# A graph layer with attention and experts: edges in groups of 256 run backwards, 15 of 25 node tiles are dispatched early, and expert tiles go between the remaining edges

## The edit

Groups have 256 edges (196 of them, in a ring of 16) and run from the highest target to the lowest. In the first 25 groups one tile of keys goes beside each; values are not made for every tile: the keys are multiplied with xn itself, and the value weights are applied once to that product. In groups 25 to 84 two tiles go through queries and MLP per round of four groups, from the highest tile down. At groups 45, 57 and 75 five finished node tiles each (20 to 24, 15 to 19, 10 to 14) are stored, normalised, gated, ranked and scattered. From group 88 on there are 27 steps: an expert tile of the rows sent so far, with four groups of edges between its two layers. After the last group the ten tiles left are dispatched five at a time, one set after the other, and the remaining expert tiles run as before. All eight experts are visited twice, with their weights loaded again. The diff, cut to the parts that set the order of the work:

```diff
-GT = 4
-HALF = GT // 2
+GT = 2
...
-SLOTS = 6
-ROUNDS = NG // SLOTS
-TAIL = NG % SLOTS
-LAG = 2
-GP = (ROUNDS + 1) * SLOTS
+GP = NG
+SL = 16
...
+BLK = 4
+KEYS = NT
+ROUNDS = -(-NT // 2)
+EARLY = 88
+STEPS = (NG - EARLY) // BLK
+
+
+DISPATCH = ((4, 45, 50, 54, 56, 60), (3, 57, 62, 66, 68, 72), (2, 75, 78, 82, 84, 90))
+EARLY_D = len(DISPATCH)
...
-
-            sp.wait_ge(counts_ready, 2)
+            sp.dma_start(slot_dram[PAD_ROW:PAD_ROW + P, :], padrows[:, :]).then_inc(out_started, 16)
+            for d, (g, *_) in enumerate(DISPATCH):
+                sp.wait_ge(settled, d + 1)
+                sp.dma_start(out_v[:, g * LG:(g + 1) * LG, :], acc[:, g * LG:(g + 1) * LG, :]).then_inc(out_stored, 16)
+
+            def load_tile(row, n, seg):
+                sp.wait_ge(tile_turned[seg], n + ONE)
+                sp.wait_ge(meta_ready[seg], n + ONE)
+                sp.dma_start(xin, slot_dram[bass.ds(row, P), :]).then_inc(tile_loaded[seg], 16)
+                sp.wait_ge(tile_loaded[seg], 16 * n + 16)
+                alone(sp)
+
+            sp.wait_ge(out_started, 32)
+            sp.wait_ge(rows_sent, 16 * 2 * LG * EARLY_D)
+            sp.wait_ge(plan_ready, 1)
+            for n in range(STEPS):
+                load_tile(sp.value_load(steprow[0:1, n:n + 1], min_val=0, max_val=PAD_ROW), n, 0)
+            load_tile(PAD_ROW, STEPS, 0)
...
+            def add(n):
+                pool.wait_ge(result_ready[0], n + 1 + ONE)
+                if n:
+
+                    pool.wait_ge(added[0], 16 * n)
+                pool.indirect_dma_start(
+                    out=out[:, :], out_offset=bass.IndirectOffsetOnAxis(ap=toki[:, n % 2:n % 2 + 1], axis=0),
+                    in_=yo[:, n % 2, :], in_offset=None, compute_op=ALU.add).then_inc(added[0], 16)
+
+            for q in range(NG):
+                if q >= SL:
+
+                    pool.wait_ge(groups_used, q - SL + 2)
+                for j in range(GT):
+                    c = column(q) + j
+                    pool.indirect_dma_start(
+                        out=ring[:, q % SL, j, :], out_offset=None, in_=y_dram[:, :],
+                        in_offset=bass.IndirectOffsetOnAxis(ap=idx[:, c:c + 1], axis=0))\
+                        .then_inc(gathered[q % SL], 16)
+                for d, (_, window, _, _, _, sent) in enumerate(DISPATCH):
+                    if q == window + 2:
+                        deviation(d)
+                    if q == sent:
+                        scatter(d)
+                if q == EARLY:
+                    pool.wait_ge(out_started, 32)
+                    pool.wait_ge(out_stored, 16 * EARLY_D)
+                n, r = divmod(q - EARLY - LEAD, BLK)
...
+            def edges(k, slot):
+
+                b = 2 * (BLK - 1 - k)
+                with pe.Fori(pe.snap(bounds[b], min_val=0, max_val=NT - 1),
+                             pe.snap(bounds[b + 1], min_val=1, max_val=NT)):
+                    p = pe.snap(pair, min_val=0, max_val=NG * NT)
+
+                    pe.wait_ge(pair_added, p + ONE)
+                    for j in range(GT):
+                        pe.wait_ge(onehot_ready, p * GT + (j + 1))
+                        mm = pe.matmul(banks[:, bass.ds(p % 2, 1), 0:C], oh[:, k % 2, j, :],
+                                       ring[:, slot, j, :] if isinstance(slot, int) else
+                                       ring[:, bass.ds(slot, 1), j, :].rearrange("p o c -> p (o c)"),
+                                       start=(j == 0), stop=(j == GT - 1))
+                        mm.then_inc((onehot_used, pair_done)[j], 1)
+                    pe.reg_add(pair, pair, 1)
+
+            def group(q):
+                if q % BLK == 0:
+                    load_bounds(2 * (NG - BLK - q))
+                edges(q % BLK, q % SL)
+
+            def keys(t):
+                if t >= 2:
+                    pe.wait_ge(k_ready, t - 1)
                 for c in range(CC):
-                    last = pe.matmul(p5[:, :], kvx[:, c, :], wkvT[:, c, :], start=(c == 0), stop=(c == CC - 1))
-                last.then_inc(kv_made, 1)
-
-            def keys_summed(t):
-                pe.wait_ge(k_ready, t + (1 + ONE))
-                pe.wait_ge(v_ready, t + (1 + ONE))
+                    last = pe.matmul(k_banks[t % 2][:, 0:C], xnT[:, t, c, :], wkvT[:, c, 0:C],
+                                     start=(c == 0), stop=(c == CC - 1))
+                last.then_inc(k_made, 1)
+
...
+            for i in range(ROUNDS + 2):
+                for s in range(BLK):
+                    q = KEYS + BLK * i + s
+                    group(q)
+                    if i == 0 and s == 0:
...
+                    if s == 0 and i < ROUNDS:
+                        attended(i)
+                    if s == 0 and 1 <= i <= ROUNDS:
+                        for d, (_, _, turns, _, ranked, _) in enumerate(DISPATCH):
+                            if q == turns + 3:
...
+                    if s == 2 and i + 1 < ROUNDS:
+                        query(i + 1)
+                    if s == 3 and 1 <= i <= ROUNDS:
+                        mix_y(i - 1)
+                    for d, (_, _, turns, gated, ranked, _) in enumerate(DISPATCH):
+                        if turns <= q < turns + 3:
+                            rows_turn(d, q - turns)
+                        if q == gated:
+                            gate(d)
+                        if q == ranked:
+                            rank(d, with_total=(d == EARLY_D - 1))
+            for q in range(KEYS + BLK * (ROUNDS + 2), EARLY):
+                group(q)
+
+
+            def turn(n, seg):
+                pe.wait_ge(tile_loaded[seg], 16 * n + 16)
+                for c in range(CC):
+                    last = pe.transpose(in_bank[:, c * P:(c + 1) * P], xin[:, c * P:(c + 1) * P], ident[:, :])
...
+                with pe.Fori(0, pe.snap(cnt, min_val=1, max_val=NT + STEPS)):
                     n = pe.snap(k, min_val=0, max_val=X * NT)
-                    pe.wait_ge(tileT_ready, n + 1)
-                    pe.wait_ge(act_ready, n * MC + ONE)
+                    pe.wait_ge(tileT_ready[seg], n + 1)
+                    pe.wait_ge(act_ready[seg], n * MC + ONE)
                     for m in range(MC):
                         if m >= 4:
-                            pe.wait_ge(act_ready, n * MC + (m - 3 + ONE))
+                            pe.wait_ge(act_ready[seg], n * MC + (m - 3 + ONE))
                         for c in range(CC):
-                            mm = pe.matmul(hbank[m % 4][:, m // 4 * P:m // 4 * P + P], w1[:, c, m * P:(m + 1) * P],
+                            mm = pe.matmul(up_banks[m % 4][:, m // 4 * P:m // 4 * P + P], w1[:, c, m * P:(m + 1) * P],
                                            xeT[:, c, :], start=(c == 0), stop=(c == CC - 1))
-                        mm.then_inc(up_made, 1)
-                    turn_tile(n + 1)
-                    pe.wait_ge(result_ready, n + ONE)
+                        mm.then_inc(up_made[seg], 1)
+                    if seg == 0:
+                        load_bounds(pe.snap(first, min_val=0, max_val=2 * (NG - BLK)))
+                        at = pe.snap(pe.snap(slot, min_val=0, max_val=NG // BLK) % (SL // BLK), min_val=0,
+                                     max_val=SL // BLK - 1)
+                        edges(0, at * BLK)
+                        edges(1, at * BLK + 1)
+                    turn(n + 1, seg)
+                    if seg == 0:
+                        edges(2, at * BLK + 2)
+                        edges(3, at * BLK + 3)
+                        pe.reg_add(slot, slot, 1)
+                        pe.reg_add(first, first, -2 * BLK)
+                    pe.wait_ge(result_ready[seg], n + ONE)
                     for m in range(MC):
-                        pe.wait_ge(act_ready, n * MC + (m + 1 + ONE))
-                        mm = pe.matmul(pg[:, 2, 0:C], h[:, m, :], w2[:, m, :], start=(m == 0), stop=(m == MC - 1))
-                    mm.then_inc(down_made, 1)
+                        pe.wait_ge(act_ready[seg], n * MC + (m + 1 + ONE))
+                        mm = pe.matmul(down_bank[:, 0:C], h[:, m, :], w2[:, m, :], start=(m == 0), stop=(m == MC - 1))
+                    mm.then_inc(down_made[seg], 1)
...
+            def late_dispatch(d, b):
+                for k in range(3):
+                    rows_turn(d, k, b)
+                gate(d)
+                rank(d)
+            late_dispatch(EARLY_D, EARLY_D % 2)
+            pe.load(cnt, latei[0:1, 0:1])
+            with pe.Fori(0, pe.snap(cnt, min_val=1, max_val=NT // LG - 1)) as i:
+                pe.wait_ge(placed, i + (EARLY_D + 1))
+                alone(pe)
+                late_dispatch(i + (EARLY_D + 1), EARLY_D % 2 ^ 1)
...
+            def edges(q):
+                if q % BLK == 0:
+                    dve.load(bounds, ranges[0:1, 2 * (NG - BLK - q):2 * (NG - q)])
+                dve.wait_ge(gathered[q % SL], 16 * GT * (q // SL + 1))
+                alone(dve)
```

(183 more changed lines are left out.)

1299 lines of the change are left out of this document (665 added, 634 removed).

## The computation

```python
xn = layernorm(x)
# 1. edges, relation r, block-diagonal weights: out[v] = sum over edges u->v of w_e * (xn[u] @ W[r])
# 2. linear attention over all nodes (8 heads), then an MLP
q, k, v = split(xn @ Wqkv.T); q = elu(q) + 1; k = elu(k) + 1
kv = k.T @ v per head; ksum = k.sum over nodes
t = (q @ kv) / (q . ksum + 1e-6)
x1 = layer_norm(t + xn) * ln1_g + ln1_b
mix = layer_norm(gelu(x1 @ W1.T + b1) @ W2.T + b2 + x1) * ln2_g + ln2_b
x = x + edges + mix
# 3. eight experts, the best two of each row
xf = layernorm(x)
top_w, top_i = top_k(xf @ Wg + bg, 2); top_w = softmax(top_w)
out = x + sum over the two chosen e of top_w * (gelu(xf @ eW1[e] + eb1[e]) @ eW2[e] + eb2[e])
```

## Baseline

| | us |
|---|---|
| median of three executions | 1112.06 (1111.72 to 1112.3) |
| profiled execution, its time | 1109.44 |
| its span | 1107.7 |

### Its profile

How to read it: one execution, slowest core, us unless ns; L and a number is a source line. 1 busy time by engine, 2 the same in 40 slices (tenths; PEclk the granted TensorE clock), 3 DMA queues, 4 the chain that set the end, 5 groups by cost and what they waited for, 6 DMA issues and landing times.

```text
span 1107.7 us, 20864 instructions
## 1 busy us (share of the span) xinstructions
PE 921.8 (83%) x5084; PEld 752.9 (68%) x5085; DVE 510.6 (46%) x1797; ACT 350.9 (32%) x806; POOL 550.2 (50%) x582
## 2 busy tenths in 40 slices
PE   4883999877878677887887851999999999999995
PEld 2441655556656565665665751999999999999994
DVE  4751444446667666677777660222222222222221
ACT  2441222213212222222123630334334333443332
POOL 4453777777777777777772574122122212222121
PEclk9999999999899999999999555999999999999998
DMA  8889333333333333333331563232342432422221
GB/s 305 344 335 313 109 105 104 104 104 104 105 104 105 105 104 104 104 104 104 102 105 54 212 222 122 35 105 41 111 109 38 136 88 34 112 36 38 38 34 24
DMA packets 54490, 129.17 MB, mean 117 GB/s; under 512 B 11102, under 2 KB 34142, under 8 KB 49024
## 3 DMA queue, kind: packets, MB, share of 16 engines
q0 software_dynamic: 29200, 65.38, 23.3%
q1 hardware_dynamic: 22128, 44.63, 11.6%
q10 hardware_dynamic: 3136, 18.86, 4.5%
HBM read 84.69 MB, written 44.15 MB: 116 GB/s over the span
## 4 chain that ended last, share of the span: by engine, by line
PE 46%; POOL 28%; issue 14%; DVE 6%; DMA 2%; ACT 2%; DVEq 1%; ACTq 1%; SPq 0%; POOLq 0%
POOL arena L395 27%; PE banks L894 17%; PE banks L887 17%; PE banks L651 4%; PE banks L756 2%; PE banks L641 1%; PE banks L865 1%; DMA ln2b<-in_vecs 1%; DVE st L913 1%; DVE oh L1017 1%; PE banks L836 1%; ACT xnT L439 1%; PE banks L719 0%; DVE arena L1047 0%; SPq L298 0%
## 5 line engine op out<-in xcount | busy, mean ns | idle before, releaser
L395 POOL DMA_INDIRECT arena<-rel_messages,idx x392 | 374.4, 955 | 130.5 <-issue 130.5
L756 PE MATMUL banks<-arena,oh 128*128 128x256 f32 x976 | 248.9, 400 | 84.6 <-DVE oh L1017 39.2
L756 PEld LDWEIGHTS banks<-arena,oh 128*128 128x128 f32 x976 | 182.6, 195 | 150.8 <-issue 129.1
L422 POOL DMA_INDIRECT out<-arena,toki x55 | 85.5, 1554 | 330.5 <-DVEq L1304 324.1
L614 ACT ACTIVATE arena<-banks,eb1T 128x128 f32<-128x128 f32 x440 | 159.8, 368 | 270.3 <-PE banks L887 241.5
L1017 DVE TENSOR_SCALAR oh<-iota,dstf,ew 128x128 f32 x488 | 140.5, 361 | 111.2 <-PE banks L756 59.4
L887 PE MATMUL banks<-arena,xn 128*128 128x128 f32 x992 | 118.4, 277 | 2.4 <-ACT arena L614 1.7
L887 PEld LDWEIGHTS banks<-arena,xn 128*128 128x128 f32 x992 | 117.1, 194 | 4.8 <-ACT arena L614 2.3
L894 PE MATMUL banks<-xn,arena 128*128 128x256 f32 x496 | 112.2, 379 | 0.0
L894 PEld LDWEIGHTS banks<-xn,arena 128*128 128x128 f32 x496 | 91.8, 190 | 11.2
L887 PE MATMUL banks<-arena,xnT 128*128 128x128 f32 x768 | 90.7, 275 | 1.0 <-ACT arena L614 1.0
(11 more groups left out here) (138 smaller groups left out, 945.3 us busy)
## 6 DMA issues: line engine op xcount, KB each, us to landing
rel_messages<-arena SPq DMA_DIRECT2D x24, 1024.0 KB, 4.5
xn<-in_ew ACTq DMA_DIRECT2D x8, 1024.0 KB, 6.0
xnT<-in_ew ACTq DMA_DIRECT2D x8, 1024.0 KB, 7.0
arena<-expert_rows SPq DMA_DIRECT2D x56, 132.0 KB
arena<-rel_messages,idx POOLq DMA_INDIRECT x392, 2.8
out<-acc SPq DMA_DIRECT2D x1, 3200.0 KB, 14.3
acc<-in_x SPq DMA_DIRECT2D x1, 1280.0 KB, 14.6
acc<-in_x SPq DMA_DIRECT2D x1, 1152.0 KB, 8.6
```

What stands on the lines that cost most here:

```text
L395: pool.indirect_dma_start(out=ring[:, s, j, :], out_offset=None, in_=y_dram[:, :], in_offset=bass.IndirectOffsetOnAxis(ap=idx[:, c:c + 1], ...
L422: pool.indirect_dma_start(out=out[:, :], out_offset=bass.IndirectOffsetOnAxis(ap=toki[:, 0:1], axis=0), in_=yo, in_offset=None, compute_op ...
L756: mm = pe.matmul(pg[:, bass.ds(p % 4, 1), 0:C], oh[:, s % 2, j, :], ring[:, s, j, :], start=(j == 0), stop=(j == GT - 1))
```

## Timing with the edit

The kernel now needs 10.0% more time.

The kernel after takes 1223.07 us (median of 4, 1221.19 to 1225.54) against 1112.18 us (1111.72 to 1113.11): a ratio of 1.0997 with a 95% interval of 1.0974 to 1.102, so 111 us slower. The profiled execution took 1224.16 us, its span is 1222.4 us. Executions of the kernel before beside them lie between 1110.03 and 1113.87 us, so a difference of 2 or 3 us in a single execution says nothing.

The account below looks back on a forecast made before the run. Gathers no longer pace; VectorE's order bounds the stretch to group 88 (550 us), then 27 steps take 380. Last edge near 930, plus 70 and 222, is 1222, less overlap: 1210 us, range 1110 to 1290.

Parts of the forecast that it names:

- The gain at the end: End of the kernel: 25 to 27 expert tiles, some 190 us, leave it; 30 tiles, 222 us, stay.
- the late dispatch: After the last edge: dispatch left there put at 70 us, against some 90 us of dispatch before.
- Reaching the first step at 550 us: Ahead of the steps: keys, 13 mixing rounds, three dispatches and the plan bring group 88 to about 550 us.
- The keys: Start of the edges: 25 key groups at 3.2 us each, from 150 us on, to 230.
- 13 rounds of four groups with mixing: Between the keys and group 88: 13 rounds at about 19 us each.
- three dispatches and the plan of the steps: Ahead of group 88: 15 to 20 us each, in VectorE's order.
- mixing's 8 us of VectorE for two tiles: Mixing rounds: of 67.6 us busy in 100, about 47 on pairs, the rest mixing; 11 us with chained waits.
- A step at 14 us: From group 88: 7.35 us expert matmuls plus four groups, one-hots alternating with TensorE, 6 to 7 us; 27 times, 380 us.
- a pair of 256 edges: Edge groups: estimated 1.8 to 2.1 us, for about 220 pairs instead of 122; a 512 pair takes 2.07 us.
- 12 us off for overlap: Whole kernel: terms summing to 1222 us, less what overlaps better than counted, predicted as 1210 us.
- The 222 us: Last stretch after the late dispatch: 30 expert tiles at about 7.4 us.
- The way the forecast named to a faster kernel: Group 88 by 460 us through good overlap, steps of 12.5 us, end near 1090 us; faster by over 0.2% 0.19.

## Review

### Why the prediction was right, and where its steps missed

**Main cause.** The change takes work out of a stage where nothing covered it and pushes other work out from under a cover. Before, GpSimd's gathers paced the edges (5.03 us for 512), and mixing (queries, attention, MLP) ran in the slack of TensorE and VectorE. Left out of the kernel before, mixing gave back 2 us (1110.22 against 1112.17), no more than executions of that kernel differ; left out of the kernel after, 116 us (1107.26 against 1223.07), of which 111 lie between the keys and the first expert tile in a step and most of the rest is one expert tile fewer. After, mixing for all tiles has to be done in 60 groups of 256, which the gathers would deliver in 60 x 2.5 = 150 us, and four of these groups with mixing took 15 to 29 us instead of 10. The loss of 111 us is of the size of mixing alone. Everything else about balances: without mixing the kernels take 1110.22 and 1107.26 us, both with 55 expert tiles.

What makes such a round long is only partly shown. TensorE and VectorE are busy for 67% and 69% of the stretch from 240 to 480 us and GpSimd for 43%, so no engine is full; they wait for each other. ScalarE's table loads are not among the causes (see the rivals below).

**The gain at the end, forecast right.** The forecast had 25 to 27 expert tiles leave the end, about 190 us, with 30 staying, and 70 us for the late dispatch. 27 steps left 29 of the 56 runs at the end; the last stretch shrank by 188.5 us, and from the last pair to the experts it is 75.3 us instead of 90.6.

**Reaching the first step at 550 us.** It came at 526.36 us, 24 us sooner. The keys were put at 150 to 230 us. Their matmuls began at 113 us in both kernels and their groups were through near 200; the pace of about 3.3 us for a key group was the forecast 3.2, its start was wrong by more than 30 us. For the rest the forecast added 13 rounds of four groups with mixing at about 19 us, and three dispatches and the plan of the steps at 15 to 20 us each, 307 to 327 us together; it was 326 us, with a mean round of 20.2. The forecast's reasons were less exact than that. It charged these pieces to VectorE's order, while at the seam ahead of the first step TensorE was busy for only 23.45 of 47 us and VectorE for 24.22, since that step needs the third dispatch to have landed. And it got mixing's 8 us of VectorE for two tiles from a stretch of 100 us in the kernel before by counting every one-hot at its full length, 47 us with the additions; they overlap, and took 40.7. Its subtraction would give some 6 us; 8.2 is right, as the kernel before without mixing shows, where VectorE had 27.2 us less to do in the 3.3 rounds of that stretch.

**A step at 14 us.** It took 14.27 us. The forecast put a pair of 256 edges at 1.8 to 2.1 us; in a step it runs in about 1.6. Its reason for the length of a step was that one-hots alternate with TensorE, and this was only partly borne out. With one of a pair's two one-hots left out a step took 14.59 us, but that edit also made the one-hot wait for all of TensorE's work on an earlier pair; with one one-hot and one matmul left out, a pair still took 1.41 us. What a small pair costs is mostly what comes with every pair: an addition of 0.42 us and 0.5 us of loop and waits on VectorE. For 512 edges the one pair read took 2.07 us; for 256 it is 1.6, not half. By the Trainium skill, page "Perfetto Trace Analysis", section "Per-instruction lifecycle: what the profiler-reported window actually captures", decoding, the wait for a semaphore and its propagation lie outside an instruction's window. The trace agrees: with one one-hot and one matmul in a pair, the one-hot ends at 910.91 us on VectorE's timeline and its matmul starts at 911.36 on TensorE's, with 0.45 us between them that stand in no row.

**Are the steps themselves a loss?** No. With 8 steps instead of 27 the kernel took 1270.78 us, 48 us more, so a tile in a step gained 48 / 19 = 2.5 us. Counted from the pieces it is 3.2: a tile at the end costs (1211.3 - 1002.0) / 28 = 7.47 us, and in a step it lengthens four groups from 10 us to 14.27. The 190 us off the end were mostly paid again inside the steps: 27 x 4.2 = 113 us over the gathers' pace.

**The sum.** The terms of the forecast gave 1222 us, from which it took 12 us off for overlap that no row stood behind; that step had no ground, and 1223 was measured. That the terms hit it to a microsecond is luck: the first step came 24 us sooner than forecast, and the steps (389.5 us against 380), the late dispatch (75.3 against 70) and the last stretch (231.2 against 222) took 24 us more. The 222 us held 30 tiles at 7.4 us and nothing beside them; 29 tiles at 7.47 make 217, and some 14 us are the start of the first and what follows the last. The way the forecast named to a faster kernel (the first step by 460 us, steps of 12.5 us) was not met on either count; for the first alone, mixing would have had to cost 66 us less than its 111.

**Rivals.** That ScalarE's order holds a mixing round up was tested by removing its Exp, Sqrt and Gelu there and the table loads with them: the kernel took 1222.23 us, 1 us less, and the rounds kept their lengths. That the steps are what loses was tested above. What is only argued concerns the 95 us by which the first tile in a step, even without mixing (415.27 us), comes after the point at which the gathers of the kernel before had passed the same edges (about 320 us, 108 groups of 2.51 us ahead of their end at 591.8). The three early dispatches and the slower key groups are the parts that the traces show, but neither was run alone. How the fixed part of a pair divides between VectorE's loop and the hand-over of semaphores stays open too.

### What to carry to other kernels

Before work is moved to fill idle time in one stage, ask what already lives in that idle time: leave that part out of the kernel as it is, and if nothing changes, it is covered, and its time comes due once the cover shrinks. A share of busy time does not tell this: TensorE was 79% busy in the gather-paced stretch, and that was both slack and the cover of all mixing. When groups are halved, price the group at its pitch with half of the work in it, not at half of the pitch. And a tile put between dependent small pieces of work gains only the difference between the pace that paced them before and the pace they have beside it.

### What the runs showed of the hardware that was not expected

Taking matmuls out of the steps made the remaining ones slower. With half of the edge matmuls left out, TensorE was busy for 81.85 instead of 84.73 of 100 us (600 to 700 us, among the steps) and the granted clock of that stretch fell from 1.00 to 0.86. The second layer of an expert tile, 16 passes, took 3.62 to 6.18 us there, 4.8 on average, instead of 3.62, and the step grew from 14.27 to 15.02 us. 1.00 is the level of 2.4 GHz, so part of that stretch ran at 1.2 GHz. What TensorE did between the expert layers were pairs of mostly 0.69 us, with gaps of 0.4 to 0.7 us ahead of the three that were read, where the kernel after has pairs of 1.13 us and gaps of 0.3 to 0.4. The kernel after with its table loads left out, executed on the same chip, kept 1.00 in that stretch. By the Trainium skill, page "TensorE: Matmul & The Clock Gate", section "What's actually happening", throttled is the default state and activity releases it. The trace agrees at its extreme: in the late dispatch, with 18.31 us of matmuls in 77 us, the granted clock was 0.53. An experiment that removes work from TensorE can so hide what it saves, and its pieces have to be compared, not only its total.
